# Biases folded into weights, a re-ordered expert loop, and result scatters with four dump areas

**Trace summary.** One profiled execution on the slowest core, in us unless ns is written; L12 is line 12 of the kernel. 1 busy time (PEld: TensorE's weight loads), 2 busy tenths in 40 slices (PEclk: granted clock), 3 DMA queues, 4 the chain that ended last, 5 costly groups with the idle time before them and its releaser, 6 DMA issues. The chain is left out here.

```text
span 1514.1 us, 26058 instructions
## 1 busy us (share of the span) xinstructions
PE 1205.2 (80%) x7499; PEld 1011.2 (67%) x7500; DVE 763.5 (50%) x2432; ACT 574.1 (38%) x1143; POOL 412.5 (27%) x478
## 2 busy tenths in 40 slices
PE   5996878954899999902899968997972899999930
PEld 4844657743788888801789857896861788888830
DVE  6326747782344444368544464445773344444438
ACT  1113642422444444453333323323430344444435
POOL 3002102673344443301000010001675244443410
PEclk9997995976999999955899979998785999999975
DMA  9301340484533333260000000000475732333346
GB/s 293 114 0 41 127 167 29 170 295 145 171 101 98 96 115 103 60 230 29 0 1 1 1 1 1 1 1 2 163 267 179 256 101 96 120 99 95 100 164 223
DMA packets 75432, 161.12 MB, mean 106 GB/s; under 512 B 11270, under 2 KB 36562, under 8 KB 75354
## 3 DMA queue, kind: packets, MB, share of 16 engines
q1 hardware_dynamic: 54794, 104.93, 20.1%
q0 software_dynamic: 19776, 54.45, 11.7%
q10 hardware_dynamic: 784, 0.79, 0.2%
HBM read 88.66 MB, written 71.47 MB: 106 GB/s over the span
## 5 line engine op out<-in xcount | busy, mean ns | idle before, releaser
L1401 PE MATMUL bank<-ew,rows 128*128 x852 | 299.0, 351 | 5.5 <-DVE rows L1080 3.0
L1403 PE MATMUL bank<-ew,rows 128*128 x852 | 274.2, 322 | 0.0
L1402 PE MATMUL bank<-low_in,rows 128*128 x852 | 273.4, 321 | 0.0
L1193 POOL DMA_INDIRECT results<-xh x142 | 141.8, 999 | 362.1 <-DVE xh L1063 255.6
L1080 DVE TENSOR_TENSOR rows<-bank,rows 128x512 fp32r<-128x512 f32 x142 | 98.3, 692 | 220.6 <-ACT rows L163 220.6
L1401 PEld LDWEIGHTS bank<-ew,rows 128*128 128x128 f32 x852 | 162.2, 190 | 14.6 <-issue 7.5
L1403 PEld LDWEIGHTS bank<-ew,rows 128*128 128x128 f32 x852 | 162.7, 191 | 12.9
L1402 PEld LDWEIGHTS bank<-low_in,rows 128*128 128x128 f32 x852 | 163.5, 192 | 6.8
L163 ACT ACTIVATE rows<-bank 128x256 fp32r<-128x256 f32 (+1 forms) x284 | 138.9, 489 | 72.4 <-PE bank L1409 69.0
L583 POOL TENSOR_TENSOR work<-work,mhalf 128x8 f32<-128x8 f32 (+1 forms) x20 | 37.9, 1895 | 453.2 <-DVE work L576 453.2
L163 ACT ACTIVATE xh<-bank 128x256 f32<-128x256 f32 (+1 forms) x181 | 76.7, 431 | 208.5 <-PE bank L1435 140.2
(11 more groups left out here) (290 smaller groups left out, 2073.6 us busy)
## 6 DMA issues: line engine op xcount, KB each, us to landing
xh<-slots_in POOLq DMA_DIRECT2D x142, 129.0 KB, 2.5
xh<-results SPq DMA_DIRECT2D x16, 1032.0 KB, 5.5
low_in<-low SPq DMA_DIRECT2D x32, 512.0 KB, 4.5
residual<-xs SPq DMA_DIRECT2D x16, 512.0 KB, 5.6
dense<-ab SPq DMA_DIRECT2D x16, 512.0 KB, 5.5
xs<-residual SPq DMA_DIRECT2D x16, 512.0 KB, 4.4
ab<-dense SPq DMA_DIRECT2D x16, 512.0 KB, 5.3
xs<-in_L_attn_a_x_dram SPq DMA_DIRECT2D x4, 1024.0 KB
```

The source lines that it names most:

```text
L1193: pool.indirect_dma_start(out=yg, out_offset=bass.IndirectOffsetOnAxis(ap=back[j % RING], axis=0), in_=yr[j % RING], in_offset=None).then_ ...
L1401: pe.matmul(o, hi, f32r(high(c)), start=(c == 0), stop=False)
L1402: pe.matmul(o, hi, f32r(low(c)), start=False, stop=False)
L1403: pe.matmul(o, lo, f32r(high(c)), start=False, stop=False)
```

**Old kernel.**

| | before |
|---|---|
| runs, us | 1510.71 median of 3 (1509.69 to 1513.66) |
| the profiled execution's own time, us | 1515.74 |
| its span, first to last instruction, us | 1514.1 |
| mean granted TensorE clock, share of full speed | 0.886 |
| TensorE busy, share of the span | 80% |
| VectorE, ScalarE, GpSimd busy | 50%, 38%, 27% |
| first tile loop, from the first to the last L1420 | 363.08 to 638.27 us |
| second tile loop, the same | 1167.91 to 1448.79 us |

**Reference program.**

```
x = x + attn_a(layernorm(x))            # linear attention, 8 heads of 8
x = x + ffn(layernorm(x))               # first expert layer
x = x + attn_b(layernorm(x))            # causal softmax attention
x = x + ffn(layernorm(x))               # second expert layer, same weights

def ffn(x):
    xn = (x - mean) * rsqrt(var + EPS) * ln_gamma + ln_beta
    abel_out = gelu(xn @ abel_w + abel_b)
    logits = xn @ moe_gate_w + moe_gate_b
    topw, topi = top_k(logits, 2); topw = softmax(topw)
    h  = gelu(xn @ ew1[e] + eb1[e])               # for the token's two experts e of 8
    eo = h @ ew2[e] + eb2[e]
    moe_out = sum over the two of topw * eo, then times expm(gens[0..2])
    gate = sigmoid([abel_out, moe_out] @ gc_w + gc_b)
    return x + abel_out * (1 - gate) + moe_out * gate
```

**Patch.** Four parts.

1. Biases into weights. A normalised row has a sum of zero over its 256 channels. Where a normalised and transposed row leaves PSUM, ScalarE now adds 1 to every element (`raised`), and every column of `ew1` and `abw` gets a constant added such that the sum of a column times 1 gives the bias. The matmuls L1420 and L1335 are gone. In `weights()` the constants are made by matmuls with 128 equal columns (`driftb`), two per expert plus one for `eb1p`, and VectorE adds them to `ew1` in place (16 operations, new). `parts` for `eb1p` and `abbp` now stands ahead of the Horner steps. `eb2p` stays as it was.
2. The loop's order. `down` is cut in two halves of six matmuls with `turn_h(j)` between them, and ScalarE does `copy_y(j-1)` last.
3. Result scatters. There are four dump areas, one for each ring buffer; a row's area comes from one more small VectorE operation (`spot`). `y_st` is now four semaphores, and the wait of a scatter for all earlier ones is gone.
4. The work on `ew1` in `context()` no longer multiplies by `ln_gamma`.

```diff
+        def raised(eng, o, i):
+            return eng.activation(o, i, ACT.Copy, bias=1.0)
...
+                    then(v.tensor_tensor(drift, bet, gam[:], ALU.subtract))
+                    then(v.tensor_scalar(drift, drift, 1.0 / C, None, ALU.mult))
                     for c in range(KC):
...
+                        v.tensor_copy(driftb[:, c, :], drift[:, c:c + 1].to_broadcast([P, P])).then_inc(drift_ok, 1)
+                    v.wait_ge(consts, 12)
+                    then(v.tensor_scalar(eb1s, eb1s, 1.0 / C, None, ALU.mult))
+                    then(v.tensor_scalar(frow, frow, 1.0 / C, None, ALU.mult))
+                    parts(eb1p, eb1s, H, E)
+                    parts(abbp, frow, C + E, 1).then_inc(rows_ok, 1)
...
+                    for e in range(E):
+                        v.wait_ge(ew1_ps, e + 1)
+                        for c in range(KC):
+                            v.scalar_tensor_tensor(ew1[:, c, e, :], ew1[:, c, e, :], gam[:, c:c + 1], bank[:, 3 + e % 2, :],
+                                                   ALU.mult, ALU.add).then_inc(ew1_ok, 1)
...
+                        if e >= 2:
+                            pe.wait_ge(ew1_ok, KC * (e - 1))
                         for c in range(KC):
-                            pe.matmul(bank[0:E, 3, :], bsel[:, c, e * E:(e + 1) * E], ew1[:, c, e, :],
-                                      start=(e == 0 and c == 0), stop=(e == E - 1 and c == KC - 1))
+                            pe.matmul(bank[:, 3 + e % 2, :], driftb[:, c, :], ew1[:, c, e, :], start=(c == 0), stop=False)
+                        pe.matmul(bank[:, 3 + e % 2, :], sel[:, e, :], eb1p[:], start=False, stop=True).then_inc(ew1_ps, 1)
...
-                    def route_back(j, k):
+                    def route_back(j, k, turn):
...
-                        after(v, y_st, 16 * (j - RING + 1))
+                        after(v, y_st[b], 16 * turn)
...
+                        v.scalar_tensor_tensor(spot[b], xr[b][:, C + 1:], -2.0 * P * b, xr[b][:, C:C + 1], ALU.max, ALU.add
+                                               ).then_inc(spot_ok, 1)
+                        v.wait_ge(spot_ok, j + 1)
+                        v.scalar_tensor_tensor(back[b], xr[b][:, C + 1:], e, spot[b], ALU.not_equal, ALU.add
                                                ).then_inc(back_ok, 1)
...
-                        after(pool, y_st, 16 * j)
                         pool.indirect_dma_start(out=yg, out_offset=bass.IndirectOffsetOnAxis(ap=back[j % RING], axis=0),
-                                                in_=yr[j % RING], in_offset=None).then_inc(y_st, 16)
+                                                in_=yr[j % RING], in_offset=None).then_inc(y_st[j % RING], 16)
...
-                        if not isinstance(j, int) or j >= 1:
-                            copy_y(j - 1, (k - 1) % RING, turn if k >= 1 else turn - 1)
                         act.wait_ge(hidT_ps, j + 1)
                         after(act, dn_ps, j - 1)
                         copy(act, f32r(hidT[k % 2][:, 0]), bank[:, 4 + k % 2, :]).then_inc(hhigh_ok, 1)
+                        if not isinstance(j, int) or j >= 1:
+                            copy_y(j - 1, (k - 1) % RING, turn if k >= 1 else turn - 1)
...
-                        loaded = [expert(t) for t in load]
-                        pe.matmul(o, sel[:, bass.ds(e, 1), :], eb1p[:], start=False, stop=True).then_inc(up_ps, 1)
-                        return loaded
+                        split(o, xrT[k % 2], range(KC), lambda c: ew1[:, c, bass.ds(e, 1), :], lambda c: low1_in[:, bass.ds(e, 1), c, :], True
+                              ).then_inc(up_ps, 1)
+                        return [expert(t) for t in load]
...
                             if behind:
-                                down(j - 1, k - 1, before)
+                                down_first(j - 1, k - 1, before)
                             turn_h(j, k)
+                            if behind:
+                                down_second(j - 1, k - 1, before)
```

More of the change, by code:

```diff
@@ L181, in weights @@
             woT = a2.take(KC, C)
-            bsel = a2.take(KC, E * E)
             bet = a2.take(KC)
+            drift = a2.take(KC)
+            driftb = a2.take(KC, P)
             bqc, bvc = a2.take(KC), a2.take(KC)
@@ L333, in parts @@
                         then(v.tensor_tensor(r, r, q, ALU.subtract))
-                        then(v.tensor_copy(o[2 * QROW:2 * QROW + rows, :], r))
+                        return v.tensor_copy(o[2 * QROW:2 * QROW + rows, :], r)
                     v.wait_ge(iotas, 7)
@@ L399, in _ @@
                     v.tensor_copy(R, bank[:, 7, :].rearrange("p (c j) -> p c j", c=KC)).then_inc(rot_ok, 1)
[L401 to L406, removed]
+                    for e in range(E):
[3 more added lines that the diff above has]
+                                                   ALU.mult, ALU.add).then_inc(ew1_ok, 1)
+                    v.wait_ge(abw_ps, 1)
                     for c in range(KC):
-                        v.tensor_scalar(abw[:, c], abw[:, c], gam[:, c:c + 1], None, ALU.mult)
+                        v.scalar_tensor_tensor(abw[:, c], abw[:, c], gam[:, c:c + 1], bank[:, 7, 0:C + E],
+                                               ALU.mult, ALU.add)
                     v.wait_ge(at_ps, 4)
                     then(v.tensor_tensor(row[:, 1, :], row[:, 0, :], bank[0:1, 5, 0:C], ALU.add))
-                    parts(vbp, row[:, 1, :], C, 1)
+                    then(parts(vbp, row[:, 1, :], C, 1))
                     v.tensor_scalar(qbias[:], bank[:, 6, 0:KC], C ** -0.5, None, ALU.mult).then_inc(vb_ok, 1)
@@ L865, in mixture @@
             back = [x.take(1, dt=I32) for _ in range(RING)]
+            spot = [x.take(1) for _ in range(RING)]
+            assert RING == DUMPS
             cb = Arena(flat(xh))
@@ L878, in mixture @@
             x_ld = [s(f"x_loaded{k}") for k in range(RING)]
-            y_st, back_ok, zy_ok = s("y_scattered"), s("back"), s("zy")
+            y_st = [s(f"y_scattered{k}") for k in range(RING)]
+            spot_ok, back_ok, zy_ok = s("spot"), s("back"), s("zy")
             xrT_ps, xhigh_ok, xrT_ok, up_ps, hid_ok = s("xrT_ps"), s("xhigh"), s("xrT"), s("up_ps"), s("hid")
@@ L960, in choose @@
                         best(found, m1, i1, oh1)
-                        v.tensor_copy(xh[:, tiles(g), C], token[:, tiles(g)]).then_inc(rows_ok, 1)
+                        v.scalar_tensor_tensor(xh[:, tiles(g), C], token[:, tiles(g)], float(E), i1, ALU.subtract, ALU.subtract
+                                               ).then_inc(rows_ok, 1)
                         v.tensor_scalar(xh[:, tiles(g), C + 1], i1, float(E), None, ALU.add).then_inc(rows_ok, 1)
@@ L1237, in _ @@
                             sp.dma_start(o[:, tiles(g), :].rearrange("p t c -> p (t c)"), i[g]).then_inc(spilled[g % 4], 16)
-                    sp.wait_ge(y_st, 16 * SLOTS)
+                    for k in range(RING):
+                        sp.wait_ge(y_st[k], 16 * len(range(k, SLOTS, RING)))
                     y = yg[0:2 * T, :].rearrange("(t p k) c -> p t (k c)", p=P, k=2)
@@ L1333, in times @@
                         for c in range(KC):
-                            pe.matmul(o, xT[g % 2][:, c, t * P:(t + 1) * P], abw[:, c, some], start=(c == 0), stop=False)
-                        return pe.matmul(o, onesb[0:2 * QROW + 1, :], abbp[:, some], start=False, stop=True)
+                            last = pe.matmul(o, xT[g % 2][:, c, t * P:(t + 1) * P], abw[:, c, some], start=(c == 0), stop=(c == KC - 1))
+                        return last
                     def route(g):
@@ L1395, in expert, with split @@
                                              min_val=0, max_val=E - 1)
-                    def split(o, rows, chunks, high, low):
-                        for c in range(chunks):
+                    def split(o, rows, chunks, high, low, stop):
+                        for c in chunks:
                             hi, lo = (f32r(rows[:, q, c * P:(c + 1) * P]) for q in range(2))
@@ L1402, in split @@
                             pe.matmul(o, hi, f32r(low(c)), start=False, stop=False)
-                            pe.matmul(o, lo, f32r(high(c)), start=False, stop=False)
+                            last = pe.matmul(o, lo, f32r(high(c)), start=False, stop=(stop and c == chunks[-1]))
+                        return last
                     def turn_x(j, k, turn):
@@ L1459, in _ @@
                     over_tiles(pe, run=run_tiles)
-                    down(SLOTS - 1, SLOTS - 1, expert(SLOTS - 1))
+                    last_expert = expert(SLOTS - 1)
+                    down_first(SLOTS - 1, SLOTS - 1, last_expert)
+                    down_second(SLOTS - 1, SLOTS - 1, last_expert)
         def attention():
```

49 lines of the change are left out of this document (25 added, 24 removed).

**Forecast.** TensorE was taken to bound the tile loop. Weights stage +8.6, bias matmul -21.3, stalls -8, loops' ends -3, router's stages -1.9 gave -25.6 us: 1485.1 us forecast for the median, range 1464 to 1504.

**Effect.** Change in run time: -2.6%.

| | before | after |
|---|---|---|
| runs, us | 1510.78 median of 8 (1507.97 to 1515.69) | 1472.19 median of 8 (1470.76 to 1472.95) |
| profiled execution, its span, us | 1515.74, 1514.1 | 1471.96, 1470.3 |
| mean granted TensorE clock | 0.886 | 0.886 |
| VectorE busy | 50% | 55% |

The ratio is 0.9742 (95% interval 0.9728 to 0.9755): 38.6 us faster, where the forecast was 25.6 us faster and 1485 us. Rival A stood at 1466 us, nearer to the measured time than the forecast.

What follows compares the result with a forecast made beforehand.

Steps and rivals of the forecast that it cites:

- Rival A: Tile loops: transposes' weights stay hidden and all early stalls go, 33.4 and 15 us gained, 1466 us; chance 0.20.
- the bias matmul: Tile loop, `up`: removing its bias matmul saves 0.15 us on each of 142 tiles, 21.3 us (10 to 33).
- the stalls: Early in the tile loops: freed scatters and loads recover half of 15 us of TensorE's waits, 8 us (0 to 15).
- an uncovered one costs about 0.10 to 0.14: Tile loop: a transposes' weight load no longer hidden under the bias matmul costs TensorE 0.10 to 0.14 us.
- The loop's order: Tile loop: moving `turn_h` six matmuls earlier adds nothing to TensorE's time; Gelu margin falls from 0.9 to 0.1 us; costed at nothing.
- rival D: Tile loop: `turn_h` waits for the Gelu, each tile 0.105 us longer, slower at 1521 us; chance 0.09.
- The hidden values get a whole period more: Tile loop: under the new order the hidden values' two parts have a whole period more to be made; no gain booked.
- Rival B: Early in the tile loops: freeing the scatters' issue does not widen transfers, so the stalls stay, 1493 us; chance 0.20.
- The loops' ends: After each tile loop's last gate part: the last scatter goes sooner, 2 and 1 us, 3 in all (1 to 5).
- The weights stage: Before the loops: bias parts ahead of the Horner steps add 6.5 us, extra matmuls 2.1; together +8.6 us (7 to 11).
- The router's stages: Dense product in each layer: four 256-column bias matmuls at half clock go, 1.9 us saved (0 to 3).
- Only work ahead of the first scatters counts: Router's stages: they end with 64 token scatters on GpSimd's queue, behind TensorE, so only savings before those shorten the time.

Runs made afterwards that it cites:

- B+S: The changed kernel with TensorE's and ScalarE's old loop order put back, keeping folded biases and new scatters: 0.9894 of the kernel before, 1497.2 us.
- O+S: The kernel before with the new loop order and the new scatters, biases not folded: 0.9922 of the kernel before, 1501.2 us.

**Why the prediction was right and where it was wrong.**

The forecast's direction and range held. The predicted time was 13 us too high, because two terms of the sum, the bias matmul and the stalls, were too small. The loop gained nearly what rival A had for it. In the profiled executions the difference is 43.8 us against a sum of 25.6; that is 5 us more than in the medians, as the profiled execution of the kernel before lies 5 us above its median.

**The bias matmul: 21.3 taken, 25 measured, and not in the way told.** The step that failed is "an uncovered one costs about 0.10 to 0.14": the transposes' weights are not uncovered. Their load starts 0.01 us after the last matmul of `up`, the register load beside it costs nothing, and the stretch that I forecast at 0.70 us is 0.58. A straight tile saves 0.25 us, all of the 0.235 of rival A and a little more. Then the crossing of the rounds, which stands in no step of mine, takes some 0.31 us of each four tiles (3.85 and 3.65 against 3.59), and the mean saving is 0.18. The experiments with longer rounds show that it is the crossing: 3.67, 3.64, 3.61 for rounds of four, eight and twenty. Before the change the same crossing cost at most 0.04. What makes it dearer can be read from the other kernels, by the distance from TensorE's last matmul ahead of the next round's `up` to its first. In the calm part of the second loop the mean of this distance is 0.04 us at a crossing and 0.03 elsewhere in B+S, where four transposes stand at the round's end. Where the bias matmul of `down` stands there it is 0.17 against 0.04 in O+S, with the bias matmul of `up` in place, and 0.28 against 0.04 in the changed kernel. So the new order exposes the crossing, and the removed bias matmul exposes more of it. What the engine does in that time was not settled.

The Trainium skill (TensorE: Matmul & The Clock Gate, Part 2) has the queue pull weight loads ahead of running matmuls; the load at 1272.00 beneath the matmul of 1271.99 agrees. By that rule alone the loop would have given 33.4 us. It gave 25, and the rest is the crossing, where it is the first matmul of the next `up` that comes late.

**The loop's order: costed at nothing, and worth some 22 us.** I took the order for neutral and weighed only the Gelu's margin, which held (0.14 us left, 0.1 forecast; rival D did not come). What I did not follow was the same period without the new order. There VectorE's low part of the hidden values becomes late as soon as the bias matmul is gone, and the distance stops at 3.80. "The hidden values get a whole period more" was a condition of the gain, not an aside. So the 21.3 us had been booked to the bias alone, which alone gives nothing (0.9987): its 8 us in the loops go in the weights stage.

**The stalls: 8 taken, 15 there and all of them gone.** The loops hold 0.5 and 1.0 us beyond 70 calm distances, the half-clock first tiles, where they held 6.6 and 12.5 by the same measure. "I take half" failed: I read 7 us for a scatter and a load as the DMA engines' capacity, but it was the latency of a chain. Unchained, they go every 3.6 us beside the same weights. Scatters alone took 15.0 us out of the loops. Rival B, the stalls that stay, is refuted. The Trainium skill (DMA: Bandwidth & Descriptors, Queues, rings and completion order) says that a ring is consumed in order, from which I drew that the freed scatters would hold up the loads. Here a single load came late, by 0.35 us in the first loop, and none in the second, with DMA busy for 66% of the stretch; the measurement decides against my inference from it.

**The loops' ends: 3 taken, some 4 measured.** The last scatter comes 0.7 and 4.0 us sooner after the gate part, the gate part itself 1.0 us sooner in each loop; the results' first rows take 0.4 and 2.5 us longer to arrive: 3.9 us.

**The weights stage: +8.6 taken, +8.1 measured.** The first Horner step, forecast near 43.7, is at 43.62, and the stage's end, forecast near 127, at 127.1. It need not have cost anything: spread over the stage, the same work is free.

**The router's stages: 1.9 taken, 1.9 measured, in part by luck.** "Only work ahead of the first scatters counts" failed. I had put 0.95 us there in each layer, and the gain comes behind them: in the first layer the second group's scatters follow the first group's by 16.75 us where it was 18.73, in the second by 15.86 where it was 16.85. (In the second layer all four kernels without folded biases have 16.8 to 16.9 us there, the ten others 15.9 to 16.1.) Part of this is lost again on later groups, and 1.6 and 0.3 us are left where the loops begin.

**`context()`: nothing taken, 2.6 measured, and no run shows it to be the edit's.** From the first statistics to the first token scatter the changed kernel takes 137.5 us and the one before 140.1. But three kernels with the same edit take 141.5. What differs is TensorE's clock there, shown in the last section. No kernel had the shorter operations on `ew1` alone, so that they give nothing is not shown.

The terms as measured: +8.1 - 2.6 - 1.9 - 42.6 (25 and 17.6 with the first tiles) - 3.9 = -42.9; the attention between the layers gives 0.7 more, the rest is spread.

**What to carry to other kernels.**

Follow the whole period as it will be without the removed work, engine by engine: the next thing that is late may make the saving nothing, and an edit that looks neutral may be what pays for it. A wait for a landing costs its latency even where bandwidth is free; when it goes, expect the whole stall back unless a table of the stretch shows the DMA engines full. In a short period look at a loop's crossing too, and at how a block of small serial operations can be placed where its engine waits anyway.

**What was not expected of the hardware.**

TensorE's clock moved one stage by up to 4 us between kernels whose code there is the same. At the start of `context()` TensorE has waited some 11 us and works with short pauses. Eight matmuls of a folded product then take 3.78 us, or 2.00. Timeline of the kernel with spread parts, whose next group of eight is slow too:

```profile
129.69 3.78 PE L798 MATMUL bank<-xh 128*128 128x256 f32 x8 [0.75 <-ACT xh L164]
```

The kernel with rounds of twenty, same code, same place, where both groups are fast:

```profile
131.27 2.00 PE L798 MATMUL bank<-xh 128*128 128x256 f32 x8 [0.75 <-ACT xh L164]
```

From 129 to 141 us the granted clock is 0.59 in the one and 0.91 in the other; from 124 to 129 us it was 0.50 in both, so the rise from 1.2 to 2.4 GHz comes sooner or later. The kernel before has the first group slow, its first 5 us from 129 at a clock of 0.56; the changed kernel, at the same distance into the stage (137.1 to 142.1 us), stands at 0.99. The stage follows, in one profiled execution of each kernel: 137.4 to 137.5 us in the seven kernels with no slow group, 140.0 to 140.4 in the four with the first group slow, 141.5 in the three with both slow. The four are those without folded biases, the other ten have them. What sets when the rise comes was not tried. A difference of this size in a stage that begins with an idle TensorE proves nothing about the stage's code. It is also the reason why the kernel with spread parts gained 8 us in the weights stage but only 4 at the first token scatter of its profiled execution.

The other surprise is the crossing of a round: 0.25 to 0.4 us at its first tile and 0.06 at the second, with "issue" in the row of the first matmul's weight load, which means that the profile shows nothing it waited for.
